# One transfer order, one hop less a pair of images, and idle products in the waits of head and tail, in a fused ViT block on eight cores

**Trace summary.** How to read it: one execution, slowest core, us unless ns; L and a number is a source line. 1 busy time by engine, 2 the same in 40 slices (tenths; PEclk the granted TensorE clock), 3 DMA queues, 4 the chain that set the end, 5 groups by cost and what they waited for, 6 DMA issues and landing times.

```text
span 236.1 us, 5469 instructions; the slowest of 8 cores (227.2 to 236.1 us)
## 1 busy us (share of the span) xinstructions
PE 206.2 (87%) x2132; PEld 157.3 (67%) x2132; DVE 149.4 (63%) x326; ACT 116.5 (49%) x174; POOL 117.8 (50%) x142
## 2 busy tenths in 40 slices
PE   6902968989999999995999999999998978998884
PEld 3302957868978877884558978775865755585573
DVE  5372386894464759868385777689688684365071
ACT  2235225142335565364387454758858554766341
POOL 1362338788049992499907097066462062006250
PEclk9975899965589999998599999999999996579799
DMA  5999749585536946755121202102313200011002
GB/s 103 163 161 193 154 105 175 151 186 155 101 115 150 209 140 141 193 172 171 57 109 52 57 0 107 69 3 87 100 33 100 107 0 3 0 34 37 0 3 68
DMA packets 21580, 23.39 MB, mean 99 GB/s; under 512 B 2598, under 2 KB 19454, under 8 KB 21556
## 3 DMA queue, kind: packets, MB, share of 16 engines
q1 hardware_dynamic: 20760, 21.55, 37.3%
q10 hardware_dynamic: 796, 1.50, 3.0%
HBM read 8.43 MB, written 1.61 MB: 43 GB/s over the span
## 4 chain that ended last, share of the span: by engine, by line
PE 52%; SPq 12%; POOL 9%; DMA 9%; ACT 7%; DVE 6%; issue 3%; ACTq 0%; POOLq 0%; DVEq 0%
PE EMB L728 11%; PE PV L907 9%; PE ST L852 8%; SPq L247 5%; DMA patches<-packed 4%; SPq L260 4%; POOL x_tok L360 4%; DMA first_raw<-in_x 3%; SPq L264 3%; PE FFN L939 3%; ACT probs L477 2%; POOL packed L342 2%; PE PV L918 2%; POOL rstd L351 2%; PE QKV L808 2%
## 5 line engine op out<-in xcount | busy, mean ns | idle before, releaser
L623 DVE TENSOR_REDUCE row_max<-SA 100x4 fp32r<-100x792 f32 x64 | 62.6, 979 | 32.1 <-PE SA L841 31.8
L477 ACT ACTIVATE probs<-ST 100x800 f32<-100x800 f32 x62 | 51.9, 837 | 29.6 <-PE ST L852 28.3
L728 PE MATMUL EMB<-wtok_sb,patches 126*100 126x128 f32 x300 | 43.9, 303 | 10.6 <-DMA patches<-packed 10.6
L728 PEld LDWEIGHTS EMB<-wtok_sb,patches 126*100 126x100 f32 x300 | 39.9, 189 | 13.3 <-issue 12.2
L360 POOL TENSOR_SCALAR x_tok<-h_tok,moments,rstd 100x128 f32<-100x128 f32 x52 | 40.7, 798 | 1.3
L386 POOL TENSOR_TENSOR h_b<-h_tok,b_sb 100x512 f32<-100x512 f32 (+1 forms) x9 | 10.3, 1149 | 55.7 <-DVE h_tok L644 55.7
L852 PE MATMUL ST<-q_hl,k_hi 32*100 32x200 f32 x248 | 35.1, 310 | 1.9 <-ACT probs L477 1.3
L852 PEld LDWEIGHTS ST<-q_hl,k_hi 32*100 32x100 f32 x248 | 21.8, 173 | 18.2 <-issue 6.8
L342 POOL COPY packed<-raw 84x980 f32<-84x980 f32 (+1 forms) x18 | 31.4, 1772 | 3.8 <-DMA raw<-in_x 3.8
L907 PE MATMUL PV<-probs,v 98*32 98x200 f32 (+1 forms) x512 | 28.7, 370 | 2.2 <-ACT probs L477 1.1
L852 PE MATMUL ST<-q_max,k_lo 32*100 32x200 f32 x248 | 29.5, 266 | 0.0
(11 more groups left out here) (123 smaller groups left out, 322.6 us busy)
## 6 DMA issues: line engine op xcount, KB each, us to landing
raw<-in_x SPq DMA_DIRECT2D x42, 150.1 KB
patches<-packed SPq DMA_DIRECT2D x26, 164.1 KB
k_hi<-k_high SPq DMA_DIRECT2D x24, 100.0 KB, 2.0
patches<-packed SPq DMA_DIRECT2D x12, 131.2 KB
out<-out_sb SPq DMA_DIRECT2D x14, 98.0 KB
q_hl<-q_high SPq DMA_DIRECT2D x12, 100.0 KB, 2.0
q_hl<-q_low SPq DMA_DIRECT2D x12, 100.0 KB, 2.0
k_lo<-k_low SPq DMA_DIRECT2D x12, 100.0 KB, 2.0
```

The lines of the kernel that those rows point to most:

```text
L477: nc.scalar.activation(probs[i % 2][:, kt, 2 * half:2 * half + 2, :], score_t_banks(unit)[0:T, :, 0:G * W], ACT.Exp, scale=DK ** -0.5)\
L623: nc.vector.reduce_max(row_max[i % 2][:, qt, 64 * half:64 * half + 64].rearrange("p (b c) -> p b c", b=2)[:, :, 1:1 + 2 * G:2], SA[0:T, :, ...
L728: last = mm(embed_bank(n, m)[0:T, c:c + D], patches[n % 2][m][0:rows, t, tt * T:(tt + 1) * T], wtok_sb[0:rows, t, :], start=t == 0, stop=t ...
```

**Starting point.**

| what | before |
|---|---|
| time, median of 3 runs | 239.9 us (238.81 to 240.23) |
| the profiled execution's own time | 238.17 us |
| span of its slowest core (the others from 227.2) | 236.1 us |
| mean granted TensorE clock, slowest core / all cores | 0.892 / 0.892 to 0.940 |
| TensorE busy | 206.2 us, 87% |
| VectorE, ScalarE, GpSimd busy | 63%, 49%, 50% |
| bytes moved by transfers | 23.39 MB, mean 99 GB/s |

**Task.**

```python
# x: (128, 3, 196, 196); 14 x 14 patches of 14 x 14 pixels; 128 features, 8 heads of 16
patches = x.reshape(B, 3, 14, 14, 14, 14).transpose(0, 2, 4, 1, 3, 5).reshape(B, 196, 588)
h = concatenate([cls, einsum('bsd,hd->bsh', patches, W) + b], axis=1) + pos     # 197 tokens
z = layernorm(h)
Q, K, V = z @ q_proj + q_bias, z @ k_proj + k_bias, z @ v_proj + v_bias        # by head
h = h + (softmax(Q @ K.T / 4) @ V) @ out_w.T
z = layernorm(h)
h = h + (gelu(z @ tril(W1).T + b1) @ tril(W2).T + b2)
```

**Patch.**

- SyncE alone issues the transfers of the head, but for the thirds of the first four images and one colour of image 0. The embedding weights come right after image 0, the position rows, constants and other weights after the hops or images that go ahead of them. The whole list of SyncE has a new order.
- From pair 2 on the first shift (s = 0) is packed straight into `patches` of the first image, for both images (84 rows); one transfer moves the second image's half over, then the first image's second shift is hopped onto the rows that this half left. That makes five hops a pair where there were six. The wait for the embedding two pairs back goes from the hop to the pack.
- TensorE starts with eleven products of 512 columns where it had nine, the idle products in the head's waits stand in other places (8, 9 and 1 before; 11, 1, 2 and 3 after), and one in the tail is gone.
- The lists of all the other engines have new orders. The steps themselves are the same.

```diff
+        moved = [sem(f"moved{p}") for p in range(2)]
...
-            return 32 * SHIFTS * (n // 2)
+            return 64 * (n // 2)
...
             def hop_first(i):
-                sp.wait_ge(*((packed_pool, 4), (packed_act, 4))[i - 2])
+                if i == 0:
+                    sp.wait_ge(blank_set, 1)
+                sp.wait_ge(*((packed_dve, 1), (packed_pool, 2), (packed_pool, 4), (packed_act, 4))[i])
                 sp.dma_start(*first_hop(i, 1)).then_inc(first_hopped[i], 16)
+
+
+
+            def hop_to(n, m, s, done):
+                sp.dma_start(patches[n % 2][m][ROWS * s:ROWS * (s + 1), 0:blocks(s), :],
+                             packed[n % 2][ROWS * m:ROWS * (m + 1), s, 0:blocks(s), :]).then_inc(done, 16)
 
             def hop(n, s):
                 sp.wait_ge(packed_pool, pool_packs(n - 1) + s + 1)
                 if s == 0:
-                    sp.wait_ge(tok_done, ln_count(n - 1))
-                for m in range(2):
-                    sp.dma_start(patches[n % 2][m][ROWS * s:ROWS * (s + 1), 0:blocks(s), :],
-                                 packed[n % 2][ROWS * m:ROWS * (m + 1), s, 0:blocks(s), :]).then_inc(hopped[n % 2], 16)
+                    sp.dma_start(patches[n % 2][1][0:ROWS, :, :], patches[n % 2][0][ROWS:2 * ROWS, :, :])\
+                        .then_inc(moved[n % 2], 16)
+                elif s == 1:
+                    hop_to(n, 1, 1, hopped[n % 2])
+                else:
+                    hop_to(n, 0, 2, hopped[n % 2])
+                    hop_to(n, 1, 2, hopped[n % 2])
+                    sp.wait_ge(moved[n % 2], 16 * (n // 2))
+                    hop_to(n, 0, 1, hopped[n % 2])
...
-            load_image(0, 0); load_image(0, 1); load_consts(); load_qkv(); load_image(1, 0); load_image(1, 1)
-            load_ffn(); load_image(2, 0); load_image(2, 1); hop_first(2); hop_first(3); load_image(3, 0)
-            load_image(3, 1); hop(2, 0); hop(2, 1); hop(2, 2); load_image(4, 0); load_image(4, 1); hop(3, 0)
-            hop(3, 1); hop(3, 2); load_image(5, 0); load_image(5, 1); hop(4, 0); hop(4, 1); hop(4, 2)
-            load_image(6, 0); load_image(6, 1); hop(5, 0); hop(5, 1); spread_q(2); spread_k_high(2); spread_k_low(2)
-            hop(5, 2); load_image(7, 0); load_image(7, 1); hop(6, 0); hop(6, 1); spread_k_high(3); hop(6, 2)
-            spread_q(3); spread_k_low(3); hop(7, 0); hop(7, 1); hop(7, 2); spread_q(4); spread_k_high(4)
-            spread_k_low(4); store(0); store(1); spread_q(5); spread_k_high(5); spread_k_low(5); spread_q(6)
-            spread_k_high(6); spread_k_low(6); store(2); store(3); spread_q(7); spread_k_high(7); spread_k_low(7)
-            store(4); store(5); store(6); store(7, 0); store(7, 1)
+            load_image(0, 0); load_wtok(); load_image(0, 1); load_image(1, 0); hop_first(0); load_rows()
+            load_image(1, 1); load_consts(); hop_first(1); load_qkv(); load_image(2, 0); load_image(2, 1)
+            hop_first(2); load_ffn(); hop_first(3); load_image(3, 0); load_image(3, 1); hop(2, 0); hop(2, 1)
+            load_image(4, 0); load_image(4, 1); hop(2, 2); hop(3, 0); hop(3, 1); load_image(5, 0); load_image(5, 1)
+            hop(3, 2); hop(4, 0); hop(4, 1); load_image(6, 0); hop(4, 2); load_image(6, 1); hop(5, 0); spread_q(2)
+            spread_k_high(2); hop(5, 1); hop(5, 2); spread_k_low(2); load_image(7, 0); load_image(7, 1); spread_q(3)
+            spread_k_high(3); hop(6, 0); hop(6, 1); spread_k_low(3); hop(6, 2); spread_q(4); spread_k_high(4)
+            spread_k_low(4); hop(7, 0); store(0); store(1); hop(7, 1); hop(7, 2); spread_q(5); spread_k_high(5)
+            spread_k_low(5); spread_q(6); spread_k_high(6); spread_k_low(6); store(2); store(3); spread_q(7)
+            spread_k_high(7); spread_k_low(7); store(4); store(5); store(6); store(7, 0); store(7, 1)
...
-                nc.gpsimd.tensor_copy(halves(packed[n % 2][0:2 * ROWS, s, 0:blocks(s), :])[:, :, :, 0:HALF],
+                    pool.wait_ge(tok_done, ln_count(n - 1))
+                dst = packed[n % 2][0:2 * ROWS, s, 0:blocks(s), :] if s else patches[n % 2][0][0:2 * ROWS, :, :]
+                nc.gpsimd.tensor_copy(halves(dst)[:, :, :, 0:HALF],
                                       by_shift(raw_of(n)[0:2 * ROWS, :], s)).then_inc(packed_pool, 1)
 
...
-            pack_share(0, 0); pack_share(1, 1); maximum_rows(); pack_share(2, 0); inverse_deviation(0, 0, 0)
-            pack_share(2, 1); inverse_deviation(0, 0, 1); keep_k_lo(0, 0); pack(2, 0); keep_k_lo(1, 0); pack(2, 1)
-            pack(2, 2); keep_k_lo(0, 1); inverse_deviation(0, 1, 0); keep_k_lo(1, 1); pack(3, 0)
-            inverse_deviation(0, 1, 1); pack(3, 1); pack(3, 2); keep_k_lo(0, 2); keep_k_lo(1, 2); pack(4, 0)
-            pack(4, 1); pack(4, 2); inverse_deviation(0, 2); normalise(0, 2); pack(5, 0); pack(5, 1); pack(5, 2)
-            inverse_deviation(0, 3); normalise(0, 3); keep_k_lo(0, 3); keep_k_lo(1, 3); pack(6, 0); pack(6, 1)
...
+            pack_share(0, 0); pack_share(1, 1); pack_share(2, 0); pack_share(2, 1); maximum_rows()
+            inverse_deviation(0, 0, 0); inverse_deviation(0, 0, 1); keep_k_lo(0, 0); keep_k_lo(1, 0); pack(2, 0)
+            pack(2, 1); pack(2, 2); inverse_deviation(0, 1, 0); keep_k_lo(0, 1); keep_k_lo(1, 1)
+            inverse_deviation(0, 1, 1); pack(3, 0); pack(3, 1); pack(3, 2); keep_k_lo(0, 2); keep_k_lo(1, 2)
+            keep_k_lo(0, 3); keep_k_lo(1, 3); pack(4, 0); pack(4, 1); pack(4, 2); inverse_deviation(0, 2)
+            normalise(0, 2); pack(5, 0); pack(5, 1); inverse_deviation(0, 3); pack(5, 2); normalise(0, 3)
+            pack(6, 0); inverse_deviation(1, 0); add_b2(0); pack(6, 1); pack(6, 2); inverse_deviation(0, 4)
...
-                if i < 2:
-                    act.wait_ge(*((packed_dve, 1), (packed_pool, 2))[i])
-                    act.dma_start(*first_hop(i, 1)).then_inc(first_hopped[i], 16)
...
-            act.dma_start(wtok_sb[:], wtok).then_inc(wtok_in, 16)
-            act.dma_start(rows_sb[:], token_rows).then_inc(rows_in, 16)
...
-            pack_share(0); position_rows(); selectors(); pack_share(1); twice_weights(); add_position(0, 0)
-            statistics(0, 0, 0); normalise(0, 0, 0); pack_share(3); add_position(0, 1); statistics(0, 0, 1)
-            mask_ffn_weights(); normalise(0, 0, 1); keep_k_raw(0, 0); keep_q_hl(0, 0); keep_q_hl(1, 0)
...
+            pack_share(0); pack_share(1); position_rows(); add_position(0, 0); statistics(0, 0, 0); selectors()
+            pack_share(3); normalise(0, 0, 0); twice_weights(); add_position(0, 1); statistics(0, 0, 1)
+            keep_q_hl(0, 0); keep_k_raw(0, 0); normalise(0, 0, 1); keep_q_hl(1, 0); keep_k_raw(1, 0); maximum(0, 0)
+            keep_k_raw(0, 1); maximum(0, 1); keep_q_hl(0, 1); mask_ffn_weights(); add_position(1, 0)
...
-            warm_up(9); embed_image(0); fill(8); embed_image(1); turn_xhat(0, 0, 0); fill(9); project_k_twice(0, 0)
-            project_q_twice(0, 0); turn_xhat(0, 0, 1); project_k_twice(1, 0); project_q_twice(1, 0)
-            project_q_twice(0, 1); project_v(0); scores(0, 0); project_q_twice(1, 1); project_k_twice(0, 1)
-            scores(0, 1); embed_image(2); project_k_twice(1, 1); scores(0, 2); embed_image(3); scores(0, 3)
-            turn_xhat(0, 1, 0); fill(1); project_q_twice(0, 2); scores(1, 0); transpose_max(0)
-            project_k_twice(0, 2); project_q_twice(1, 2); project_k_twice(1, 2); both(1, 1, 0, 0); embed(2, 0)
-            both(1, 2, 0, 1); turn_xhat(0, 1, 1); embed(2, 1); both(1, 3, 0, 2); project_k_twice(0, 3); embed(2, 2)
-            both(2, 0, 0, 3); transpose_max(1); embed(2, 3); project_k_twice(1, 3); weigh_v(0); both(2, 1, 1, 0)
-            project_q_twice(0, 3); embed(3, 0); embed(3, 1); project_v(1); embed(3, 2); project_q_twice(1, 3)
...
+            warm_up(11); embed_image(0); fill(11); embed_image(1); turn_xhat(0, 0, 0); fill(1)
+            project_q_twice(0, 0); project_k_twice(0, 0); fill(2); project_q_twice(1, 0); project_k_twice(1, 0)
+            turn_xhat(0, 0, 1); scores(0, 0); project_v(0); project_q_twice(0, 1); project_k_twice(0, 1)
+            scores(0, 1); embed_image(2); project_q_twice(1, 1); scores(0, 2); project_k_twice(1, 1); embed_image(3)
+            scores(0, 3); turn_xhat(0, 1, 0); fill(3); scores(1, 0); project_k_twice(0, 2); transpose_max(0)
+            project_q_twice(0, 2); project_k_twice(1, 2); both(1, 1, 0, 0); project_q_twice(1, 2)
+            turn_xhat(0, 1, 1); both(1, 2, 0, 1); project_k_twice(0, 3); project_q_twice(0, 3); both(1, 3, 0, 2)
+            both(2, 0, 0, 3); transpose_max(1); project_q_twice(1, 3); project_k_twice(1, 3); embed(2, 0)
+            embed(2, 1); embed(2, 2); embed(2, 3); both(2, 1, 1, 0); weigh_v(0); both(2, 2, 1, 1); turn_output(0)
+            project_v(1); both(2, 3, 1, 2); turn_back(0); embed(3, 0); both(3, 0, 1, 3); transpose_max(2)
+            embed(3, 1); embed(3, 2); turn_xhat(0, 2); embed(3, 3); project_q(2); weigh_v(1); both(3, 1, 2, 0)
```

(110 more changed lines are left out.)

48 lines of the change are left out of this document (removed).

**Effect.** New time over old: 0.928, so faster.

The changed kernel takes 223.3 us (median of 4 runs, 222.02 to 227.72) against 239.4 us (238.13 to 240.23): 0.928 times the time of before, 95% interval 0.921 to 0.936. That is 16 us less; 4 us were forecast, and the time lies far outside the range of 231.0 to 240.5 us. The times of one kernel scatter by up to some per cent, as single cores stand longer at half clock in some runs; medians are of all runs, and ratios with their intervals leave the slow runs out.

The account below looks back on a forecast made before the run. It took the kernel as bound by TensorE where fed (busy 87% of the span); 5.5 and about 1 us gained, 2 us lost, the middle cancelling: 239.9 - 4.4 gives 235.5, taken as 235.8 us, 8 in 10 between 231.0 and 240.5.

Parts of the forecast that it names:

- from there on TensorE is nearly always busy, so a head that ends sooner moves the end: After the head: the head ends 4 to 4.5 us sooner and the end moves with it, if transfers keep up.
- GpSimd's blocked list delaying the layer norms: Pairs 4 to 6: TensorE starves and drops to half clock, giving 243.5 us; slower by over 1% had chance 0.13.
- the hop takes 4 to 5 us instead of 10.04: Head, first embedding's hop: with fewer transfers issued ahead of it, its flight shortens, 5.5 us gained.
- 1 us for the clock of the first embedding: Head: TensorE idles less beforehand, so twenty products run nearer 2.36 us than 4.08 us, about 1 us gained.
- 2 us lost to a copy and late weights: Head: VectorE's 1.85 us copy ahead of the first normalisation, and later q and k weights, cost 2 us.
- One hop less and a pack that waits about cancel: Middle: one hop less for each of six pairs saves about 5 us; packs awaiting embeddings and hops awaiting hops offset it.
- the 5 us which the prediction took out of SyncE's queue: Middle, SyncE's issues: one hop less for each of six pairs takes about 5 us out of the queue.

**Why the prediction was wrong.**

The direction was right; the size was a quarter of the measured one (4.4 us forecast, 16 us measured). The step that failed is "from there on TensorE is nearly always busy, so a head that ends sooner moves the end": it put the middle of the kernel at nothing, and there, at about 104 us, TensorE's clock fell to half for 6.8 to 13.7 us on all eight cores. The change takes that fall away.

**The main cause: one place in GpSimd's list, and TensorE's clock behind it.** In the kernel before, GpSimd waited 4.83 us for the pixels of the last pair and packed them in three parts. Two layer norms that TensorE needs much sooner, the second of pair 0 and the first of pair 4, stood between and behind these packs; the change puts both ahead of them. Moving these norms, and nothing else, brings 239.3 to 231.7 us, 7.6 of the 16 us. On core 0, otherwise equal, it saves 7.1 us: TensorE's waits from 95 to 120 us shrink by 1.3 us, and its granted clock stays at 1.00 where it stood at 0.69 and 0.63 for 10 us each, which is 6.8 us of full-clock work (the parts overlap a little).

On seven of the eight cores the fall comes before TensorE waits for pair 4's norm. What precedes it is the wait for pair 0's, 0.15 to 0.96 us long, and one of 0.6 us for a maximum, which is there with the norms moved too; only on core 5 does the clock fall inside the wait for pair 4's norm, which is 2.02 us there. Which of the two norms had to move, and how a wait as short as 0.15 us on core 6 can be enough, is not shown. That their place is the cause is: in the profiled executions every core of the two kernels with the old place falls there (16 of 16), and none of the 24 cores of three with the norms moved.

The prediction named "GpSimd's blocked list delaying the layer norms" and a drop to half clock as something the change might bring; they were what it took away. Both were in the page of before: the clock row has a slice at 0.5 at 112 to 118 us, and the chain runs through GpSimd's packs and `x_tok` just ahead of it.

The Trainium skill, TensorE: Matmul & The Clock Gate, section "HAM oscillation — how this bites in real kernels", tells of a kernel whose waits for data put the array back to half clock again and again. The traces agree that waits do this, and here short ones are enough: none ahead of the fall is over 1 us on seven of the eight cores.

Over the whole kernel the clock is a large part of the gain as well: the share not granted, times the span, is 18.8 us in the mean of the eight profiled cores before and 9.2 us after, and the mean core is 12.0 us shorter. Some of that clock was lost while TensorE waited, so 9.6 us is an upper estimate of its part.

**The second cause: the head, transfers and lists together.** The step "the hop takes 4 to 5 us instead of 10.04" missed: it took 8.57. The embedding still began 4.0 us sooner, since the first pixels landed 1.9 us sooner, the copy and issue gained another 0.6, and the flight 1.5, with nine of SyncE's transfers issued ahead of the hop instead of fourteen. The step "1 us for the clock of the first embedding" missed too: its twenty products took 4.56 us, before 4.08. The step "2 us lost to a copy and late weights" had the wrong sign: VectorE packs image 3 in the gap while GpSimd computes the deviation, and doubles the weights behind the first norm, so that between the first embedding and the first maximum (of VectorE's 64 over the scores, maximum 0) another 4.3 us are saved on core 0 (39.8 - 21.2 = 18.6 us before, 31.1 - 16.8 = 14.3 us after). The head thus ends 8.7 us sooner, not 4 to 4.5. With the norms moved, the whole new head is worth 6.3 us more (231.7 to 225.4 us). Its transfers alone, under the old lists, moved the time from 239.3 to 238.0 us and the first maximum by 0.2 us, as VectorE then stood before the constants.

**"A head that ends sooner moves the end" held only in part.** In the changed kernel all of the head's gain is gone at maximum 16 (85.7 against 85.6 us): a wait of 2.3 us and the clock at 0.66 from 45 to 60 us (5.1 us lost) are most of it. With the norms moved, the new head and the old orders behind it, maximum 16 starts at 79.2 us. Most of what the changed kernel gains in the end, 8.1 of 12.3 us of core span (the median over all cores and runs), it gains between maximum 16 and 32 (37.1 us, before 45.2), where the half clock was. Whether it would be slower with the old head was not tried.

**"One hop less and a pack that waits about cancel" is shown for one half only.** With six hops again, and the pack still waiting, the changed kernel took 224.9 against 223.3 us, ratios to before 0.929 and 0.928 with intervals that nearly coincide. So the 5 us which the prediction took out of SyncE's queue were worth nothing. The chain of before suggests why, though no run tests it: from 66 to 94 us it is mostly SyncE's issues, which lead to the pixels of pair 7 and GpSimd's packs, and the list of GpSimd decided whom these delayed. No run prices the pack's wait; in the trace of after GpSimd waits 6.8 us for it on core 0, three times, while TensorE waits for no patches after the first embedding.

**The idle products** are at most a small part: with those of before, 226.9 us and a core span of 221.2 against 219.6 us, intervals overlapping.

**What stays open.** The norms and the new head together take 239.3 to 225.4 us; the last 2 us are not told apart by a run. The time is that of the slowest core, and in the changed kernel it lies 1.8 us above the median core (221.4 and 219.6), in the kernel with the norms moved and the new head alone 6.3 us above it (223.7 and 217.4). Before, the three slowest cores are those that drop to half clock late for 13.6 us; core 5, the slowest, also stands at half clock from 49 to 66 us. Core 5, then core 0 in the same stretch (length; busy us and instructions of TensorE, its weight loads, VectorE, ScalarE and GpSimd; granted clock, DMA share, GB/s):

```profile
195.00:200.00 5.00, 4.28 (x32) 2.37 (x30) 2.07 (x3) 2.49 (x4) 1.28 (x2) 0.61 0.02 3
200.00:205.00 5.00, 5.00 (x48) 3.02 (x44) 1.61 (x2) 3.20 (x4) 0.00 (x0) 0.50 0.00 0
205.00:210.00 5.00, 5.00 (x46) 4.14 (x38) 2.36 (x4) 3.05 (x4) 0.00 (x0) 0.53 0.00 0
```

```profile
195.00:200.00 5.00, 4.43 (x62) 2.64 (x62) 2.96 (x4) 4.24 (x6) 0.00 (x0) 1.00 0.00 0
200.00:205.00 5.00, 4.63 (x52) 3.93 (x53) 3.71 (x7) 3.82 (x6) 0.30 (x1) 1.00 0.15 40
```

The same list, with nearly the same waits ahead (0.72 and 0.75 us before the last turned tokens), costs one core 1.95 + 2.5 + 2.35 = 6.8 us and the other nothing. That the changed kernel's cores lie closer together is measured; which of its orders does it is not. Nor was it tried whether the changed kernel loses its gain when the two norms alone are put back behind the packs.

**What to carry to other kernels.**

Look at the row of the granted clock before the list of waits: a stall of under 1 us that is followed by half clock cost 6.8 us here, and the waits alone do not show it. On an engine with a fixed list, move what the bottleneck needs next ahead of work that waits for data needed much later. Reorder transfers and the lists that consume them together: here the transfers of the head alone gave about 1%.
